# TensorE's loop in the first attention over two batches instead of four, and its program of the masked attention written out

### Which function is being tuned?

```python
def reference(x, ctx_1024, mask, g_xattn, g_ffn, ...):
    # x, ctx_1024: (32, 128, 128); mask: (32, 128, 128)
    x = x + tanh(g_xattn[0]) * L0_xattn(layernorm(x), ctx_1024, ctx_1024)         # 16 heads of 64, no mask
    x = x + tanh(g_ffn[0]) * L0_ffn(layernorm(x))                                # sigmoid(xr Wr) * (relu(xk Wk)^2 Wv)
    x = x + tanh(g_xattn[1]) * L1_xattn(layernorm(x), ctx_1024, ctx_1024, mask)   # 16 heads of 8, biases, mask
    x = x + tanh(g_ffn[1]) * L1_ffn(layernorm(x))                                # 8 experts, top 2, LoRA in and out
    return x

def attention(query, key, value):                    # both attentions
    q, k, v = heads(query @ Wq), heads(key @ Wk), heads(value @ Wv)
    attn = softmax(where(mask == 0, -inf, q @ k.T * scale))
    return merge(attn @ v) @ Wo
```

### What does the change do?

In the first attention, TensorE's loop has a body of two steps and runs 14 laps instead of 7; ScalarE's and VectorE's loops stay as they are. In the masked attention, TensorE no longer calls `sets_in` but has its eight sets as straight code, with constants where the loop's register stood; ScalarE and VectorE still call it. The matmuls and their order are the same.

```diff
@@ -1022,9 +1022,9 @@
                 turn_peak(0)
                 pe.wait_ge(blanks_ready, 3)
                 step(0, 0, 32, first=True)
-                with pe.Fori(0, QUADS) as i:
-                    for j in range(1, 5):
-                        step(4 * i + j, j % 2, 32 * i + 16 * (j // 2) + 32)
+                with pe.Fori(0, (B - 4) // 2) as i:
+                    step(2 * i + 1, 1, 16 * i + 32)
+                    step(2 * i + 2, 0, 16 * i + 48)
                 step(B - 3, 1, 16 * (B // 2), after=2)
                 step(B - 2, 0, after=1)
                 step(B - 1, 1, after=0)
@@ -1739,7 +1739,12 @@
                     for g in range(G - 1):
                         mask_scores(0, 0, 0, g)
                     project_q(1)
-                    sets_in(pe, run)
+                    run(0, 0, 1, 1, first=True)
+                    for s in range(1, SETS - 3):
+                        run(s, s % 2, s // 2 + 1, (s + 1) // 2 + 1)
+                    run(SETS - 3, 1, SETS // 2 - 1, SETS // 2)
+                    run(SETS - 2, 0, SETS // 2, SETS // 2, more=1)
+                    run(SETS - 1, 1, SETS // 2, 0, more=0)
                     times_v(B - 1, T - 1, 1, 3)
                     turn_o(B - 1, None)
                     output(B - 1)
```

### What did one profiled run look like?

The page is one execution under the profiler, slowest core; times in us unless marked ns, Lnnn a source line. Parts: engine busy times, 40 slices in busy tenths (PEclk is TensorE's granted clock), DMA queues, the critical chain, the costliest instruction groups (busy, mean ns, idle before and its releaser), DMA issues. The chain is left out here.

```text
span 1054.3 us, 36382 instructions
## 1 busy us (share of the span) xinstructions
PE 910.4 (86%) x13140; PEld 650.8 (62%) x13185; DVE 799.2 (76%) x2015; ACT 647.4 (61%) x1275; POOL 576.5 (55%) x874
## 2 busy tenths in 40 slices
PE   0659899989898989969289979998589999999997
PEld 0548787878787878746145545555346666666665
DVE  4589898989898989838378758886357787778775
ACT  2237677767676777736157757776446566666664
POOL 3354555655454655625446757777635555555554
PEclk9979999999999999979599989999779999999999
DMA  8430000000000000000000000000000000000000
GB/s 204 127 96 13 13 12 14 17 14 12 13 12 14 17 13 11 5 1 2 13 19 17 18 15 16 16 17 7 2 1 12 2 11 11 10 0 10 10 11 12
DMA packets 36915, 22.10 MB, mean 21 GB/s; under 512 B 20470, under 2 KB 32300, under 8 KB 36780
## 3 DMA queue, kind: packets, MB, share of 16 engines
q1 hardware_dynamic: 35116, 18.85, 6.9%
q10 hardware_dynamic: 1664, 1.25, 0.5%
HBM read 12.74 MB, written 2.10 MB: 14 GB/s over the span
## 5 line engine op out<-in xcount | busy, mean ns | idle before, releaser
L631 POOL TENSOR_TENSOR prob_lo<-prob,prob_hi 128x512 f16<-128x512 f32 x128 | 147.0, 1159 | 155.7 <-ACT prob_hi L679 153.4
L1823 POOL TENSOR_TENSOR g_s<-g,g_s 128x512 f16<-128x512 f32 x128 | 145.6, 1158 | 141.7 <-ACT g_s L1856 141.7
L1369 POOL TENSOR_TENSOR pr_lo<-pr,pr_hi 128x512 f16<-128x512 f32 x128 | 144.0, 1157 | 76.7 <-ACT pr_hi L1436 76.7
L1955 DVE SCALAR_TENSOR_TENSOR g<-bank,cols,silu 128x512 f32<-128x512 f32 x128 | 93.9, 747 | 42.7 <-ACT silu L1849 21.9
L1849 ACT ACTIVATE silu<-bank,cols 128x512 f32<-128x512 f32 x128 | 86.9, 685 | 59.9 <-PE bank L117 58.9
L1435 ACT ACTIVATE pr<-bank 128x512 f32<-128x512 f32 x128 | 80.1, 626 | 40.3 <-PE bank L1657 40.3
L1856 ACT ACTIVATE g_s<-g 128x512 f16<-128x512 f32 x128 | 79.8, 628 | 33.0 <-DVE g L1955 19.6
L115 PE MATMUL bank<-zT,up 128*128 128x512 f16 x256 | 98.3, 384 | 0.0
L116 PE MATMUL bank<-zT,up 128*128 128x512 f16 x256 | 98.1, 383 | 0.0
L117 PE MATMUL bank<-zT,up 128*128 128x512 f16 x256 | 98.0, 383 | 0.0
L1965 DVE SCALAR_TENSOR_TENSOR acc<-bank,gate,acc 128x128 f32<-128x128 f32 x256 | 72.0, 344 | 27.5 <-PE bank L117 26.9
(11 more groups left out here) (292 smaller groups left out, 3315.3 us busy)
## 6 DMA issues: line engine op xcount, KB each, us to landing
ctx_in<-ctx SPq DMA_DIRECT2D x32, 64.0 KB, 1.8
ctxT<-xcT SPq DMA_DIRECT2D x32, 64.0 KB, 2.0
q_slots<-q_all SPq DMA_DIRECT2D x32, 64.0 KB, 1.9
x_out<-acc SPq DMA_DIRECT2D x8, 256.0 KB, 2.3
w_s<-L_ffn_W SPq DMA_DIRECT2D x1, 1024.0 KB, 10.4
k_groups<-k_all SPq DMA_DIRECT2D x32, 32.0 KB, 1.9
wq_s<-L_xattn_w_q SPq DMA_DIRECT2D x1, 512.0 KB, 4.0
wk_s<-L_xattn_w_k SPq DMA_DIRECT2D x1, 512.0 KB, 5.1
```

Of the source, the lines that this page charges most:

```text
L631: pool.tensor_tensor(prob_lo[:, par, :], prob[:, par, :], prob_hi[:, par, :], ALU.subtract).then_inc(problo_done, 1)
L1369: pool.tensor_tensor(pr_lo[:, g, :], pr[:, g, :], pr_hi[:, g, :], ALU.subtract).then_inc(c_lo, 1)
L1823: pool.tensor_tensor(g_s[:, e % 2, c, 1, :], g32[:, c, :], g_s[:, e % 2, c, 0, :], ALU.subtract).then_inc(g_lo, 1)
L1955: dve.scalar_tensor_tensor(out=g32[:, c, :], in0=H3B[c][:, :], scalar=b3_col[:, C * e + c:C * e + c + 1], in1=silu[:, c, :], op0=ALU.add, ...
```

### How fast was the old version?

| what | before |
|---|---|
| time, median of 3 runs | 1054.38 us |
| profiled execution, its own time | 1056.06 us |
| its span in the profile | 1054.3 us |
| mean granted TensorE clock | 0.951 |
| busy: TensorE, its weight loads | 910.4 us (86%), 650.8 us (62%) |
| busy: VectorE, ScalarE, GpSimd | 799.2 us (76%), 647.4 us (61%), 576.5 us (55%) |
| instruction queues q8 and q14 | 1.80 MB and 0.20 MB |

### Did it help?

Change in run time: -3.0%.

| what | before | after |
|---|---|---|
| time, median of 4 runs | 1054.2 us (1053.16 to 1056.99) | 1023.11 us (1020.57 to 1024.13) |
| ratio, with its 95% interval | 1 | 0.9697 (0.9672 to 0.9723) |
| span of the profiled execution | 1054.3 us | 1021.4 us |
| instruction queue q8 | 110 packets, 1.80 MB | 49 packets, 0.80 MB |
| mean granted TensorE clock | 0.951 | 0.958 |

The account below looks back on a forecast made before the run. TensorE's program was taken to bound the first attention: 23.8 us saved there, less 1.5 for VectorE, with the masked attention's 3.66 us jump gone, in all 26 us. Forecast 1028 us, 8 times in 10 between 1021 and 1036.

Parts of the forecast that it names:

- The main cause: TensorE's loops: a long lap (about 1,740) is fetched anew at each jump, which waits; a short lap stays where read.
- the one lap without a jump behind it: First attention, last of seven four-batch laps: 44.4 us against 48.8; its pace gives 310.8 us for 28 batches.
- 13 cheap jumps: First attention with two-batch laps: 13 jumps back at 0.13 us over an exit, 1.6 us in all.
- a nearly full VectorE: First attention: VectorE, busy for 43.3 us of a lap's work, is nearly full afterwards; takes 1.5 us back.
- The price of a jump: First attention: each jump back costs about 4.4 us, part of it at the lower granted clock after the gap.
- The sum for the time before: First attention before the change: 48.0 + 5 x 48.8 + 44.4, given as 336.2 us.
- the step that failed: Masked attention: its one jump back, 3.66 us, is gone, as straight code is read ahead.
- The way to slower: Every jump outside the expert loop costs the same: seven more at 4.4 us, less 3.7, 1081 us; slower: chance 0.06.
- The forecast's rival: Jumps outside the expert loop cost 4.4 us whatever the lap, making 1081 us; slower by over 0.3%: chance 0.06.

### Why was the prediction right, and where it was wrong?

**The main cause was as forecast: TensorE's jumps back had waited for code to be fetched again, and laps that stay where they are read do not.** In the first attention the branch fell from 3.5 to 0.21 us in the median. Padding the short lap with idle instructions to the old lap's 1,847, without any further work, brought 3.5 us back and nine more packets of the instruction queue for each jump; padding it to 1,329 left it at 0.21 us. With only this loop changed to two batches a lap, the kernel took 1026.41 us against 1058.4.

**The first attention was sized well.** The forecast took 28 batches at the pace of the one lap without a jump behind it, plus 13 cheap jumps and 1.5 us for a nearly full VectorE: 22.3 us less. The traces show 337.2 us down to 315.6, 21.6 less, with TensorE busy for 22.60 of 22.60 us. The price of a jump was taken whole, 4.4 us, with the low clock behind the gap. The 1.5 us were put down to VectorE; TensorE's rows show no wait for it (VectorE is busy for 21.75 of 22.60 us), so that part of the account is not shown. The sum for the time before, given as 336.2 us, adds up to 336.4.

**The masked attention was mis-sized: 3.7 us forecast, 9.9 measured.** This is the step that failed. It priced the branch alone, while the same forecast had taken jumps of the first attention with what follows them. The measured 9.9 us are 4.0 in the batch with the gap, 4.0 in the next, at a granted clock of 0.57 for that batch, and about 2 of small differences in looped batches (7.05 us for one that takes 6.65 as straight code). What those 2 us wait for is open. Register arithmetic of the loop was the guess, but TensorE's idle time ahead of the transposes of the attention output was 12.8 us in all with the loop (7.1 ended by VectorE, 5.7 by "issue") and 12.3 without it.

**The cause given for the masked attention was wrong too.** The forecast put its gain down to the jump being gone from straight code. With the first attention's loop changed alone, the masked loop, which that kernel leaves as it was, had its jump fall from 3.66 to 0.21 us, and the kernel had already a ratio of 0.9702 (0.9678 to 0.9726), against 0.9697 (0.9672 to 0.9723) with both: writing the masked attention out adds nothing that the runs can tell, and 2.1 us by the traces (205.7 against 203.6 us). Writing it out alone, on the kernel before, gives 9 us (ratio 0.9906, 0.9874 to 0.9937).

**What decided was also where a lap lies, not its length alone, as the forecast had it.** Shortening the first attention's lap by 918 instructions moved the masked lap to another place in the fetched packets. With the masked lap moved on again by 150 idle instructions at the head of the program, where TensorE waits for weights, its jump took 4.0 us again and the kernel 7 to 8 us more; moving it on by 106 in the kernel before made its jump 0.21 us, but the laps of the first attention rose from 48.8 to 52.05 us, so that this kernel as a whole became slower (1069.1 us against 1056.84).

How many packets a lap touches is an estimate; a packet's true border is in no row. The queue's packets are of 16.4 KB (1.80 MB in 110). The masked lap had its second stall at the same instruction in two positions 768 instructions apart, so the length of a packet in instructions goes into 768; and nine packets a jump for 1,847 instructions fit 256 (with 192 a lap would need ten, with 384 five or six). Taking each second stall as the start of a packet (instruction 41 of the long lap in the kernel before with 106 idle instructions ahead, instruction 75 of the masked lap in the kernel before), the laps that stayed touch 7 packets at most and those fetched anew 8 or 9. That seven stay and eight do not fits every jump of TensorE in the eight kernels that were run. The packets fit it as well, with one read ahead beyond the lap's end: nine a jump where the lap touches eight (45 over five jumps), and one more for most jumps where it touches nine (49 over five).

The Trainium skill's page "Runtime: NRT & Kernel Launch", in its section "Instruction fetch mechanics", says that TensorE's instruction memory holds 128 KiB, 2048 instructions, is a FIFO that is refilled in blocks of 16 KiB (256 instructions), and that a taken branch to code outside the current window of two pages has to wait for a fetch. By the blocks and the wait the trace agrees (packets of 16.4 KB; 3.5 us against 0.21). By the two pages it does not: laps of 929, 1,319 and 1,329 instructions, all longer than two blocks, jumped back in 0.21 us. Nor does it if all 2048 instructions are taken as the window: laps of 1,730 and 1,847 would stay, and here both were fetched again, the first of them in some positions only. The measurement decides. The same section gives the wait behind a branch as one reason why kernels prefer full unrolling where possible; 14 short laps show no need of it here, since 13 jumps of 0.21 us are 2.7 us in all.

**The way to slower was not taken.** The forecast's rival held that every jump outside the experts' loop costs the same whatever the lap, which made 1081 us. The short lap's jumps at 0.21 us rule it out; with the short lap padded to the old length they did cost 3.5 us each, twice as many as before.

The range held: 1023.1 us in 1021 to 1036. The two profiled executions are 32.9 us apart, 6.9 more than the 26 of the forecast: 6.2 more in the masked attention and 2.4 in the loading stage, which the forecast left out and the change does not touch (chance, as far as the traces show), against 0.7 less in the first attention and 1 us lost between the two. The medians are 31.1 us apart.

### What carries over to other kernels?

Look at the branch row of each loop and at the idle "issue" before the first matmul of a lap: 3.5 us instead of 0.2 says that the lap is fetched anew, and the price is the gap and the low clock behind it, 4.4 to 8 us here. Shorten the lap until it surely stays; of the laps here those of 1,329 instructions and fewer always did, 1,730 did in some positions, and 1,847 never. Near that bound any edit ahead of a loop can move it over the edge, so compare the branch rows of all loops, also of untouched stages, before an effect is put down to the edit.

### What did the runs show of the hardware that was not expected?

- 106 idle instructions, run while TensorE waited for weights anyway (its first loop starts at 80.5 us against 80.4), changed the kernel's time by 12 us (1056.84 to 1069.1; the spans of the two profiles, 1054.3 and 1069.6 us, are 15.3 apart): 7.7 us won in the masked stage (213.6 to 205.9 us) and over 20 lost in the first attention (337.2 to 359.9 us), where a second stall came behind the jumps, 5.1 us in six of them.
- One gap of 3.62 us (by the weight loads) in the masked attention came with a granted clock of 0.50 for about 10 us, while gaps of 2.63 and 3.13 us at jumps of the first attention left it at 1.00 and one of 2.98 us did not. The page "TensorE: Matmul & The Clock Gate" of the Trainium skill tells, in its part on the HAM clock gate, of two levels, half rate and full rate, and the trace shows both (0.50 and 1.00). What the low clock costs in the first attention can be read from jump to jump in the kernel before: about 1 us of a lap.

```profile
129.59:178.72 49.13, 46.50 (x868) 39.49 (x869) 43.32 (x108) 35.22 (x76) 26.27 (x56) 0.97 0.06 14
178.72:226.88 48.16, 44.94 (x868) 38.04 (x869) 43.36 (x108) 35.21 (x76) 26.26 (x56) 1.00 0.06 14
```

- The same code of the first attention, at the same place, had jumps of 3.51 us in the median in the kernel before and 3.83 in the one with only the masked attention written out.
